# A smaller first step in the prologue of an attention and experts kernel, with transposes in TensorE's waits

## The diff under test

x's first row is loaded, and its statistics and roots taken, chunk by chunk. The first group's loads are made pair by pair (`load_first`): q of both pairs and k of pair 1 by SyncE, k of pair 0 by ScalarE ahead of its root of the other 24 tiles. TensorE transposes the identity, into banks that nothing reads then, before the weights arrive (14 times), before each of four waits for the stores (6), before the first score (36), and after each unit that has no preparation left (4). The maxima of the first group are transposed two units later, and the first units wait for maxima one by one throughout.

```diff
--- before.py
+++ after.py
@@ -41,6 +41,7 @@
 TWO_ONES = struct.unpack("<f", b"\x80\x3f\x80\x3f")[0]
 
 ROOT_STEPS = 3 * 4 + 1
+WARM, WARM_STORES, WARM_LOADS, WARM_UNIT = 14, 6, 36, 4
 
 EARLY = NCH - 2
 EPS = 1e-5
@@ -224,6 +225,7 @@
             return 2 * (w % 2)
 
         x_loaded = [sem(f"x_loaded{i}") for i in range(B)]
+        x_first = [sem(f"x_first{i}") for i in range(C0)]
         w_loaded = sem("w_loaded")
         ident_zero = sem("ident_zero")
         ident_ready = sem("ident_ready")
@@ -250,6 +252,7 @@
         v_psum = sem("v_psum")
         v_ready = sem("v_ready")
         aug_loaded = [sem(f"aug_loaded{i}") for i in range(NG)]
+        first_loaded = [sem(f"first_loaded{i}") for i in range(PAIRS)]
         mrow_loaded = [sem(f"mrow_loaded{i}") for i in range(NG)]
         vaug_ready = sem("vaug_ready")
         s_done = sem("s_done")
@@ -317,6 +320,18 @@
 
         TERM_BLOCKS = ((0, 3), (3, 2), (5, 1))
 
+        def load_first(eng, aug, side_parts, pair, side):
+
+            tok = bass.ds(0, S)
+            for e in range(2):
+                head = 2 * pair + e
+                for at, n in TERM_BLOCKS:
+                    rows = slice(e * HALF + at * DH, e * HALF + (at + n) * DH)
+                    terms = slice(0, n * DH) if side == 0 else slice((3 - n) * DH, 3 * DH)
+                    eng.dma_start(aug[rows, 0, pair, :], side_parts[head, terms, tok]).then_inc(first_loaded[pair], 16)
+
+        FIRST_LOADS = 2 * 2 * 3 * 16
+
         def load_group(sp, row, g):
 
             tok = bass.ds(row * S, S)
@@ -389,6 +404,10 @@
                 sp.dma_start(x_sb[:, b * TB:(b + 1) * TB, :],
                              x_tiles[:, b * TB:(b + 1) * TB, :]).then_inc(x_loaded[b], 16)
 
+            def load_x_chunk(c):
+                sp.dma_start(x_sb[:, c * CT:(c + 1) * CT, :],
+                             x_tiles[:, c * CT:(c + 1) * CT, :]).then_inc(x_first[c], 16)
+
             def store_chunk(c):
 
                 tok = slice(c * CH, (c + 1) * CH)
@@ -401,7 +420,8 @@
                     sp.dma_start(k_parts[:, (2 - a) * DH:(3 - a) * DH, tok],
                                  parts[:, k % 4, a, :]).then_inc(parts_out[k % 4], 16)
 
-            load_x(0)
+            for c in range(C0):
+                load_x_chunk(c)
             for i, w in enumerate((w_q, w_k, w_v, w_o)):
                 sp.dma_start(w_raw[:, i, :], w).then_inc(w_loaded, 16)
             for b in range(1, B):
@@ -411,7 +431,11 @@
 
             for i in range(4):
                 sp.wait_ge(parts_out[i], 16 * 3 * C0 // 2)
-            for g in range(3):
+            for pair in range(PAIRS):
+                load_first(sp, q_aug, q_parts, pair, 0)
+            sp.wait_ge(aug_clear, 2)
+            load_first(sp, k_aug, k_parts, 1, 1)
+            for g in range(1, 3):
                 sp.wait_ge(aug_clear, 2 * (g + 1))
                 load_group(sp, 0, g)
             for c in range(C0, NCH - 1):
@@ -703,7 +727,8 @@
                 act.activation(v_tok[:, CT * c:CT * (c + 1), :],
                                ps[:, bank, :].rearrange("p (t e) -> p t e", e=P), ACT.Copy).then_inc(v_ready, 1)
 
-            root(0, slice(0, TB))
+            for c in range(C0):
+                root(c, slice(c * CT, (c + 1) * CT))
 
             act.wait_ge(wT_psum, 1)
             act.activation(w_T[:, 0, :], ps[:, 7, 0:P], ACT.Copy, scale=float(DH) ** -0.5).then_inc(wT_ready, 1)
@@ -717,7 +742,11 @@
                     act.wait_ge(resid_ready, u + 1)
                     act.activation(parts[:, u % 4, 1, :], resid[:, u % 2, :], ACT.Copy).then_inc(part2_ready, 1)
                 keep_v(c, 4 + c % 2)
-            root(1, slice(TB, T))
+            for i in range(4):
+                act.wait_ge(parts_out[i], 16 * 3 * C0 // 2)
+            act.wait_ge(aug_clear, 2)
+            load_first(act, k_aug, k_parts, 0, 1)
+            root(2, slice(TB, T))
 
             def normalise(t):
 
@@ -849,6 +878,12 @@
         @block.tensor
         def _(pe):
             pe.wait_ge(ident_ready, 1)
+            def stay_warm(n):
+
+                for _ in range(n):
+                    pe.transpose(ps[:, 3, 0:P], ident[:], ident[:])
+
+            stay_warm(WARM)
             pe.wait_ge(w_loaded, 64)
             for i in range(4):
                 mm = pe.transpose(ps[:, 7, i * P:(i + 1) * P], w_raw[:, i, :], ident[:])
@@ -910,8 +945,10 @@
 
                 g = w // UNITS
                 e, pair, t = unit_of(w)
-                if w % UNITS == 0 and half == 0:
-                    pe.wait_ge(aug_loaded[g % NG], (row + g // NG + 1) * LOADS)
+                if row == 0 and w in (0, UNITS // 2) and half == 0:
+                    pe.wait_ge(first_loaded[2 * w // UNITS], FIRST_LOADS)
+                elif w % UNITS == 0 and half == 0:
+                    pe.wait_ge(aug_loaded[g % NG], (row + g // NG + (1 if g % NG else 0)) * LOADS)
                 rows = slice(e * HALF, e * HALF + TERMS)
                 mm = pe.matmul(ps[:, tr_bank(w) + half, :], q_aug[rows, g % NG, pair, t * P:(t + 1) * P],
                                k_aug[rows, g % NG, pair, half * CH:(half + 1) * CH], start=True, stop=True)
@@ -943,17 +980,28 @@
                 prepare(c, stage)
             pe.wait_ge(xT_ready, C0)
             pe.wait_ge(resid_ready, 2 * C0)
+            for i in range(4):
+                stay_warm(WARM_STORES)
+                pe.wait_ge(parts_out[i], 16 * 3 * C0 // 2)
+            stay_warm(WARM_LOADS)
             for w in range(UNITS + 2 * LEAD):
-                if w == UNITS:
-
-                    max_transpose(0, tr_bank(UNITS))
+                if w >= 2:
+                    pe.wait_ge(max_done, w - 1)
+                stages = preparations[AHEAD + w * 2 // 3:AHEAD + (w + 1) * 2 // 3]
+                if w == UNITS + 2:
+
+                    max_transpose(0, tr_bank(w))
+                    for c, stage in stages:
+                        prepare(c, stage)
                     pe.wait_ge(max_kept, 1)
-                elif w >= 2:
-                    pe.wait_ge(max_done, w - 1)
                 for half in range(2):
                     score_half(0, w, half)
-                for c, stage in preparations[AHEAD + w * 2 // 3:AHEAD + (w + 1) * 2 // 3]:
-                    prepare(c, stage)
+                if w != UNITS + 2:
+                    for c, stage in stages:
+                        prepare(c, stage)
+                if w * 2 // 3 >= len(preparations):
+                    for _ in range(WARM_UNIT):
+                        pe.transpose(ps[:, 4, 0:P], ident[:], ident[:])
             pe.wait_ge(stage_ready, 2 * (NCH - C0))
             pe.wait_ge(v_ready, NCH)
             for place in range(HG):
@@ -1157,7 +1205,9 @@
             def layer_norm_stats(call, tiles):
 
                 for t in range(*tiles):
-                    if t % TB == 0:
+                    if t < TB and t % CT == 0:
+                        dve.wait_ge(x_first[t // CT], 16)
+                    elif t % TB == 0:
                         dve.wait_ge(x_loaded[t // TB], 16)
                     dve.bn_stats(stats[:, t, :], x_sb[:, t, :]).then_inc(stats_done, 1)
                 for t in range(*tiles):
@@ -1166,6 +1216,10 @@
                 dve.wait_ge(mv_done, tiles[1])
                 part = slice(*tiles)
                 dve.tensor_scalar(var_eps[:, part], mv[:, part, 1], EPS, None, ALU.add).then_inc(var_done, 1)
+
+            def layer_norm_roots(call, tiles):
+
+                part = slice(*tiles)
                 dve.wait_ge(std_done, call + 1)
                 dve.reciprocal(rstd[:, part], std[:, part]).then_inc(rstd_step, 1)
                 refine(5 * call, part)
@@ -1183,7 +1237,8 @@
                 dve.tensor_tensor(r, r, n, ALU.mult).then_inc(rstd_step, 1)
                 dve.wait_ge(rstd_step, base + 5)
 
-            layer_norm_stats(0, (0, TB))
+            layer_norm_stats(0, (0, CT))
+            layer_norm_roots(0, (0, CT))
 
             def normalise(t):
                 dve.tensor_scalar(xn[:, t, :], x_sb[:, t, :], mv[:, t, 0:1], rstd[:, t:t + 1],
@@ -1193,13 +1248,15 @@
 
                 dve.wait_ge(xT_psum, c + 1)
                 dve.tensor_copy(xnT[:, c * CH:(c + 1) * CH], ps[:, c % 2, :]).then_inc(xT_ready, 1)
-                if c + 1 < C0:
-                    for t in range(CT * (c + 1), CT * (c + 2)):
-                        normalise(t)
 
             for t in range(CT):
                 normalise(t)
-            keep_xT(0)
+            layer_norm_stats(1, (CT, TB))
+            dve.wait_ge(xT_psum, 1)
+            dve.tensor_copy(xnT[:, 0:CH], ps[:, 0, :]).then_inc(xT_ready, 1)
+            layer_norm_roots(1, (CT, TB))
+            for t in range(CT, TB):
+                normalise(t)
             for c in range(C0):
                 for u in (2 * c, 2 * c + 1):
                     if u >= 2:
@@ -1215,7 +1272,8 @@
                     dve.tensor_tensor(parts[:, u % 4, 2, :], resid[:, u % 2, :], parts[:, u % 4, 1, :],
```

(6 more changed lines are left out.)

## The program it belongs to

```python
# x: (4, 1024, 128) f32; 16 heads of 8
x = x + attention(layernorm(x), w_q, w_k, w_v, w_o)      # softmax(q k^T / sqrt(8)) v, then w_o
x = x + experts(layernorm(x), router, w1, w3, w2, ws1, ws3, ws2)
# experts: a shared one, silu(x ws1) * (x ws3) @ ws2, for every token,
# and the best of 8 by the router, its input scaled by sigmoid(score)
```

## Where the time went without the edit

| what | value |
|---|---|
| time, median of 3 | 895.8 us |
| profiled execution: its time, its span | 898.72 us, 896.8 us |
| TensorE, VectorE, ScalarE, GpSimd busy | 93%, 80%, 76%, 20% of the span |
| idle of TensorE ahead of line 916, until k_aug was loaded | 15.2 us, once |
| TensorE's busy time in 25 to 30 and 30 to 35 us | none |
| granted clock in 25 to 30, 30 to 50, 50 to 55, 80 to 90, 90 to 100 us | 0.69, 0.50, 0.92, 0.83, 0.76 |

### One profiled run, no edit

One profiled execution on the slowest core, in us unless ns is written; L12 is line 12 of the kernel. 1 busy time (PEld: TensorE's weight loads), 2 busy tenths in 40 slices (PEclk: granted clock), 3 DMA queues, 4 the chain that ended last, 5 costly groups with the idle time before them and its releaser, 6 DMA issues. The chain is left out here.

```text
span 896.8 us, 20080 instructions
## 1 busy us (share of the span) xinstructions
PE 837.2 (93%) x7706; PEld 342.5 (38%) x7706; DVE 721.2 (80%) x929; ACT 681.1 (76%) x1338; POOL 182.3 (20%) x360
## 2 busy tenths in 40 slices
PE   4398899999999999999999999999999999999997
PEld 3132222222223322222332222223232599777787
DVE  5688899999999999999989999998972155444445
ACT  2375699999998999999789999979999723334331
POOL 5054200000003100000310000140017413400174
PEclk9689799999999999999999999999999999999999
DMA  4743832202032020213201021200001210122235
GB/s 136 131 99 95 238 54 58 56 11 58 24 93 54 12 58 5 58 37 78 41 5 41 6 40 40 63 5 5 6 6 42 67 34 1 59 58 59 63 103 139
DMA packets 60237, 50.22 MB, mean 56 GB/s; under 512 B 11792, under 2 KB 49776, under 8 KB 60144
## 3 DMA queue, kind: packets, MB, share of 16 engines
q1 hardware_dynamic: 58096, 44.74, 20.9%
q0 software_dynamic: 2048, 4.20, 1.6%
HBM read 29.38 MB, written 19.14 MB: 54 GB/s over the span
## 5 line engine op out<-in xcount | busy, mean ns | idle before, releaser
L1226 DVE TENSOR_REDUCE neg_max<-ps 128x1 f32<-128x1024 f32 x512 | 587.1, 1214 | 26.6 <-PE ps L916 25.8
L767 ACT ACTIVATE probs<-ps 128x512 f32<-128x512 f32 x1024 | 554.0, 597 | 36.8 <-PE ps L930 23.9
L974 PE MATMUL ps<-probs,v_aug 128*32 128x256 f32 x4096 | 328.3, 392 | 12.3 <-ACT o_rows L811 5.9
L916 PE MATMUL ps<-k_aug,q_aug 48*128 48x512 bf16 x1024 | 310.1, 388 | 21.6 <-DMA k_aug<-k_parts 15.2
L930 PE MATMUL ps<-q_aug,k_aug 51*128 51x512 bf16 x1024 | 308.9, 384 | 1.4 <-DVE max_parts L1248 1.1
L974 PEld LDWEIGHTS ps<-probs,v_aug 128*32 128x32 f32 x4096 | 81.2, 108 | 222.4 <-issue 119.5
L930 PEld LDWEIGHTS ps<-q_aug,k_aug 51*128 51x128 bf16 x1024 | 61.3, 94 | 207.6 <-ACT probs L767 175.7
L825 ACT ACTIVATE probs<-ps 128x352 f32<-128x352 f32 (+1 forms) x78 | 37.0, 475 | 52.0 <-PE ps L1086 39.6
L916 PEld LDWEIGHTS ps<-k_aug,q_aug 48*128 48x128 bf16 x1024 | 57.6, 94 | 45.7 <-DVE neg_max L1226 28.4
L1405 DVE TENSOR_TENSOR probs<-probs,ps 128x384 f32<-128x384 f32 x32 | 17.6, 553 | 67.0 <-ACT probs L825 37.6
L1414 DVE TENSOR_TENSOR probs<-probs,ps 128x352 f32<-128x352 f32 x46 | 24.0, 521 | 56.9 <-ACT probs L825 56.1
(11 more groups left out here) (123 smaller groups left out, 476.4 us busy)
## 6 DMA issues: line engine op xcount, KB each, us to landing
q_parts<-probs SPq DMA_DIRECT2D x24, 128.0 KB, 2.3
k_parts<-probs SPq DMA_DIRECT2D x24, 128.0 KB, 2.3
q_aug<-q_parts SPq DMA_DIRECT2D x32, 96.0 KB
k_aug<-k_parts SPq DMA_DIRECT2D x32, 96.0 KB
probs<-x_sorted SPq DMA_DIRECT2D x46, 64.0 KB
y_sorted<-probs SPq DMA_DIRECT2D x46, 64.0 KB
w<-L_ffn_w_eDF SPq DMA_DIRECT2D x2, 1408.0 KB, 8.0
x_sorted<-zeros SPq DMA_DIRECT2D x7, 384.0 KB, 2.8
```

The source lines that it names most:

```text
L767: act.activation(probs[:, n % 2, head_at(n, p), :], ps[:, ring_bank("scores", n, p), :], ACT.Exp).then_inc(exp_done, 1)
L916: mm = pe.matmul(ps[:, tr_bank(w) + half, :], q_aug[rows, g % NG, pair, t * P:(t + 1) * P], k_aug[rows, g % NG, pair, half * CH:(half + 1) ...
L974: mm = pe.matmul(ps[32 * j:32 * j + 32, ACC, queries], v_aug[:, g % 2, t, j, :], probs[:, n % 2, j, queries], start=(t == 0 and part == 0) ...
L1226: dve.tensor_reduce(neg_max[:, w // UNITS % 2, u:u + 1], ps[:, tr_bank(w):tr_bank(w) + 2, :], mybir.AxisListType.XY, ALU.max, negate=True) ...
```

## Expected

Up to the first score one chain of latencies bounds the kernel, and gains there should reach the end. 4.5 + 2.5 + 3.5 + 2.5 = 13 us, from 895.8 to about 882.8; predicted 882.5 us, range 877.5 to 887.

## Measured

Run time went down by 1.2%.

The changed kernel took 885.08 us, the median of 4 runs (884.64 to 885.94), against 895.75 us in the same comparison (895.55 to 897.75): a ratio of 0.988, with a 95% interval of 0.9857 to 0.9904, or 10.7 us less. The two profiled executions lie further apart, with spans of 896.8 and 884.1 us: the one before took 898.72 us, 3.0 us above its median.

A forecast was written before the change was run, and what follows sets the result against it.

The forecast's parts named there:

- the first chunk: Start of kernel: statistics of four tiles instead of eight, faster projections; first store, and with it the last, 2.5 us earlier.
- the first maxima: Around 87.75 us, VectorE idle 1.62 us: with maxima transposed two units later and the clock held, 2.5 us less.
- The read-back: First load's issue to first score: only one pair, half the bytes, two queues ahead; 9.95 to about 5.5 us.
- The clock behind the first score: Chunk prepared at clock 0.50 took 11.23 us, the next 7.69; if the turns hold the clock, minus 3.5 us.
- The way to a slower kernel: Before first score: turns at low clock outlast loads, ScalarE's issues delay second root; about 899 us; slower 0.01.

## Afterwards

### Why the prediction was right in direction and range, and wrong in three of its four sizes

The forecast was 882.5 us (877.5 to 887), from a sum of 13 us less; measured were 885.08 us against 895.75, 10.7 us less. Traced up to the first copy of the accumulators in the main loop the gain was 11.5 us, and it was still 11.5 us at the last copy. The traced execution of the kernel before took 3.0 us more than its median and that of the changed kernel 0.9 more than its own, so about 2 us of any difference between the two traces belong to that pair. The kernel before varied from 890.99 to 898.79 us in 29 runs of the two other comparisons, with a mean granted clock of 0.984 in its quickest and 0.975 in its slowest one, so part of what the two traces show as won at the clock, it has in some executions by itself. That the sum came near the measured gain is in part luck: in the traces 3.1 us too much at the clock and 1.1 us too much at the first chunk stand against 2.4 us too little at the first maxima.

**Main cause: two stretches, the read-back (4.7 us) and the first maxima with the start of the main loop (4.9 us).** The first score waits for the stored parts of q and k to be read back. With one pair instead of the whole group ahead of it, in two queues, the stretch from the first load's issue to the first score fell from 9.95 to 5.21 us; in one queue it was 6.50 us, so the loads by pairs, half the bytes in as many loads, gave 3.45 us and the second queue 1.3. The kernel before with these loads alone took 891.52 us against 893.38 (ratio 0.9961, 0.9934 to 0.9989), with the first score 5.3 us earlier and the first copy 3.7 us earlier. The other half came from the last chunk's transposes to that copy, which took 39.6 us before and 34.7 after. Without any turns it took 36.9 us, all of the loss behind the first exponential of the main loop; with the maxima transposed ahead of unit 32 again 37.3 us, all of the loss ahead of it. So the turns after the last units, which hold TensorE's clock at 1.00 from 80 to 90 us (0.70 and 0.50 without any), gave 2.2 us, and the later maxima, which shorten a wait of TensorE from 2.93 to 1.34 us, gave 2.7. With these late turns alone, and none earlier, the stretch took 34.7 us as well.

**The read-back, forecast at 4.5 us: right, 4.74.** That it is a stretch of its own, set by how much stands ahead of the first score, held in every variant (4.80 to 6.50 us with the pairs). That what it gains reaches the end held only in part: with the pair-by-pair loads alone, the first score came 5.3 us earlier and the first copy 3.7, mostly since the second chunk among the scores met the low clock too and took 9.53 us where it had taken 7.69.

**The clock behind the first score, forecast at 3.5 us: this step failed.** It said that if the turns hold the clock, the first chunk prepared among the scores takes as long as the later ones. They did not hold it: the clock was 0.50 from 35 to 40 us and 0.53 to 45 us, and the chunk took 10.29 us after 11.23 before; from the first score to the last transposes the change won 0.4 us. With the turns ahead of the first score taken out the chunk took 9.43 us, and in two more executions with them, of kernels that differ from the changed one elsewhere, 8.40 and 9.68 us, so no gain by them can be told from the spread. TensorE had stood still 1.10 us between the last turn and the first score and 0.89 us before the next chunk's transposes. With more turns in these gaps the clock stayed at 1.0 and the chunk took 7.78 us. So the price was right, 3.45 us from 11.23 to 7.78, but the turns as written end before the gaps that count. Why the same turns and gaps cost 0.6 us in one execution (8.40 against 7.78) and 2.5 in another (10.29) is open. The Trainium skill, "TensorE: Matmul & The Clock Gate", section "What's actually happening", has the low clock as the default that activity lifts. The traces agree in part: from 35 to 40 us the clock was 1.00 with the gaps filled and 0.50 without, but TensorE was busy for all of these 5 us in both.

**The first maxima, forecast at 2.5 us: right mechanism, size too small.** The sum counted VectorE's idle time and some clock ahead of the main loop, and up to the first exponential the gain was 2.3 us (17.3 to 15.0), near the 2.5. It left out the start of the loop. The trace of the kernel before already showed that the low clock went on into the loop, with 1.98 us from values to values at 101.66 and 103.64 us; after the change a step takes 1.11 us from the start. Of the stretch's 4.9 us some 2.6 lie behind the first exponential (97.47 to 119.7 us before, 88.55 to 108.2 after).

**The first chunk, forecast at 2.5 us: too large for the traced execution, 1.25 at the first store and 1.44 at the first load.** Two things took it back. The projections were to run faster behind the turns and did not: four took 3.78 us after 3.75. And they got a new wait. ScalarE takes the second chunk's root ahead of its copy of the transposed weights, so that TensorE waited 2.44 us for the weights; VectorE had finished the first transposed chunk at 11.82 us, and the projection started at 12.65, so about 0.8 us of it counted. The size also varies by execution: of the six traces with this prologue three have the first store at 13.5 us, 3.1 us earlier than the 16.64 before, and three at 15.4, by chance meetings of VectorE and GpSimd that are told at the end. No run has this part of the change alone.

The way to a slower kernel did not come about: ScalarE's six loads ended at 29.86 us and its second-row root started at 29.91, when the variances had just come, and the turns ended 1.1 us before the first pair's loads.

### What to carry to other kernels

In a chain of latencies ask how many bytes stand ahead of the first use, and load that part first; a second queue then takes off only what issuing costs. Work put into TensorE's waits paid here where it reached the next real work without a gap, and could not be told from nothing where it stopped about a microsecond short: read the granted clock of the stretch behind it, and follow a low clock past the wait into the loop that comes after, since that is where it costs. When a step is moved ahead, look at what now stands behind it in the other engines' program order.

### What the runs showed of the hardware that had not been expected

A small VectorE instruction can take as long as a GpSimd clearing beside it. The timeline of the changed kernel, and then that of the kernel without turns, which has the same instructions there:

```profile
4.97 0.90 DVE L1218 TENSOR_SCALAR var_eps<-mv 128x4 f32<-128x4 f32 x1
...
9.98 1.81 POOL L571 MEMSET v_aug<- 128x2048 f32 x1
...
10.12 1.69 DVE L1218 TENSOR_SCALAR var_eps<-mv 128x4 f32<-128x4 f32 x1
```

```profile
4.72 0.17 DVE L1218 TENSOR_SCALAR var_eps<-mv 128x4 f32<-128x4 f32 x1
...
9.12 0.83 DVE L1218 TENSOR_SCALAR var_eps<-mv 128x4 f32<-128x4 f32 x1
```

The same instruction took 0.17, 0.83, 0.90 and 1.69 us. The longest ended at 11.81 us, 0.02 us behind the clearing at 9.98 us (11.79). A quarter of a microsecond at the first instruction (4.97 against 4.72 us) so became 1.9 us at the first store (15.39 against 13.52), and the six executions with this prologue fall into two groups, at 13.5 and at 15.4 us. It need not be this instruction: with all loads in one queue it took 0.17 us from 4.82 us on, another small one took 1.04 us at 5.87 us instead, and the first store came at 15.42 us as well. The Trainium skill, "GPSIMD Engine Reference", section "Specifications", says that GpSimd shares its interfaces to SBUF with VectorE, with contention for VectorE instructions in a two-port mode or with two SBUF inputs. The trace agrees in that the longest of these instructions ended with a clearing; in which mode they ran, no run here shows. That moving the clearings would take the spread away was not tried.

The clock is not settled by the program alone: at the start of the main loop, behind the same turns after the last units, it was 1.00 in the changed kernel (85 to 95 us) and 0.66 in the kernel with more turns behind the first units (85 to 90 us), and that cost 1.3 us up to the copy (36.0 against 34.7 us). Why is open.
